# Four buffers of scales, and GpSimd's chain of scales no longer ordered behind VectorE's products

## What was changed

The scales get four buffers instead of two, indexed by the group modulo 4, and the readers follow. GpSimd's chain no longer waits for VectorE's products of the step, waits for the router's weights of one pair earlier, and for TensorE's and ScalarE's readings of the scales two groups earlier. The order of GpSimd's instructions is the same: chain, product, clearing, next chain; the clearing still waits for the products.

```diff
-    ...; rs = S("b_rs", [128, 2, 12])
+    ...; rs = S("b_rs", [128, 4, 12])
...
-                e.matmul(X[:, 0:4], rev[:, :], rs[:, (G + 7) % 2, 0:4], ...).then_inc(scale_turned, 1)
+                e.matmul(X[:, 0:4], rev[:, :], rs[:, (G + 7) % 4, 0:4], ...).then_inc(scale_turned, 1)
...
-                                     scale=rs[:, (G + LAG + 1) % 2, 8 + r:9 + r])
+                                     scale=rs[:, (G + LAG + 1) % 4, 8 + r:9 + r])
...
-                v, n = q % 2, R_STEPS * q + 1
+                v, n, z = q % 2, R_STEPS * q + 1, q % 2 * 2
...
-                                    rs[:, :, 4:8, None].to_broadcast([128, 2, 4, 8]), ALU.mult).then_inc(r_step, 1)
+                                    rs[:, z:z + 2, 4:8, None].to_broadcast([128, 2, 4, 8]), ALU.mult).then_inc(r_step, 1)
...
-                                    rr[:, v, 0, :].rearrange("p (g r) -> p g r", g=2), rs[:, :, 4:8], ALU.mult
+                                    rr[:, v, 0, :].rearrange("p (g r) -> p g r", g=2), rs[:, z:z + 2, 4:8], ALU.mult
...
-                w.wait_ge(p_ready, min(G, NG) // 2)
-                w.wait_ge(z_ready, min(G - 3, NG))
+                w.wait_ge(p_ready, (min(G, NG) - 2) // 2)
...
-                w.wait_ge(scale_turned, min(G - 8, NG))
-                w.wait_ge(tn3_ready, min(G - LAG - 2, NG))
-                e.tensor_tensor(rs[:, u, c], ss[:, u, 2, c], k["mhalf"][:, c], ALU.pow).then_inc(scaled, 1)
+                w.wait_ge(scale_turned, min(G - 10, NG))
+                w.wait_ge(tn3_ready, min(G - LAG - 4, NG))
+                e.tensor_tensor(rs[:, G % 4, c], ss[:, u, 2, c], k["mhalf"][:, c], ALU.pow).then_inc(scaled, 1)
...
-                    e.tensor_tensor(pp[:, G // 2 % 2, u, 32:36], ss[:, u, 2, 4:8], rs[:, u, 4:8], ALU.mult).then_inc(std_ready, 1)
+                    e.tensor_tensor(pp[:, G // 2 % 2, u, 32:36], ss[:, u, 2, 4:8], rs[:, G % 4, 4:8], ALU.mult).then_inc(std_ready, 1)
```

More of the change, by code:

```diff
@@ L1027, in phase_bc @@
     x1 = S("b_x1", [128, NX1, 4, 128]); P = S("b_P", [128, NPB, 4, 8, 128]); xf = S("b_xf", [128, NU, 4, 128])
-    st = S("b_st", [128, 2, 12, 6]); ss = S("b_ss", [128, 2, 3, 12]); rs = S("b_rs", [128, 2, 12])
+    st = S("b_st", [128, 2, 12, 6]); ss = S("b_ss", [128, 2, 3, 12]); rs = S("b_rs", [128, 4, 12])
     lr = S("b_lr", [128, NLR, 4, 9]); lg = S("b_lg", [128, 2, 8, 8]); mx = S("b_mx", [128, 2, 8, 8])
@@ L1112, in tensor @@
                 w.wait_ge(scaled, G + 8)
-                e.matmul(X[:, 0:4], rev[:, :], rs[:, (G + 7) % 2, 0:4], start=True, stop=True).then_inc(scale_turned, 1)
+                e.matmul(X[:, 0:4], rev[:, :], rs[:, (G + 7) % 4, 0:4], start=True, stop=True).then_inc(scale_turned, 1)
             elif stage == "experts":
```

## The computation

```python
def _ln_t(v, eps=1e-5):                  # over the 128 channels of a token
    m = jnp.mean(v, axis=-1, keepdims=True)
    s = jnp.var(v, axis=-1, keepdims=True)
    return (v - m) / jnp.sqrt(s + eps)   # _ln_c: the same over channels, eps=1e-6

x = x + _L0_conv_ref(_ln_c(x), ...)      # deformable convolution
t = _to_tokens(x)
t = t + _L0_ffn_ref(_ln_t(t), ...)       # 8 experts, softmax router, best 2 mixed
x = _from_tokens(t, x)
x = x + _L1_conv_ref(_ln_c(x), ...)      # fft2, mix of channels, ifft2, real part
t = _to_tokens(x)
t = t + _L1_ffn_ref(_ln_t(t), ...)       # 64 experts, each takes its best 8 tokens

def _L0_ffn_ref(x, router_w, router_b, expert_w, expert_b):
    router_probs = jax.nn.softmax(x @ router_w + router_b, axis=-1)
    top_p, top_i = jax.lax.top_k(router_probs, 2)
    top_p = top_p / jnp.sum(top_p, axis=-1, keepdims=True)
    expert_out = jnp.einsum('bnd,edc->bnec', x, expert_w) + expert_b
    gathered = jnp.take_along_axis(expert_out, top_i[..., None], axis=2)
    return jnp.einsum('bnk,bnkc->bnc', top_p, gathered)
```

## Where the time went without the edit

| what | before |
|---|---|
| time, median of 3 runs | 3716.45 us (3716.29 to 3724.53) |
| the profiled execution: its own time, span of its trace | 3721.06 us, 3719.3 us |
| busy over the span: TensorE, VectorE, ScalarE, GpSimd | 93%, 76%, 47%, 55% |
| granted TensorE clock, mean | 0.952 of full speed |

### Its profile

How to read it: one execution, slowest core, us unless ns; L and a number is a source line. 1 busy time by engine, 2 the same in 40 slices (tenths; PEclk the granted TensorE clock), 3 DMA queues, 4 the chain that set the end, 5 groups by cost and what they waited for, 6 DMA issues and landing times. The chain is left out here.

```text
span 3719.3 us, 89516 instructions
## 1 busy us (share of the span) xinstructions
PE 3471.8 (93%) x30679; PEld 2278.8 (61%) x30679; DVE 2835.3 (76%) x8858; ACT 1759.2 (47%) x5333; POOL 2049.9 (55%) x3060
## 2 busy tenths in 40 slices
PE   5999999999999999999987999999999999995668
PEld 4776777777777776777754555555555555553445
DVE  4777777777777767777637999999999999996534
ACT  3444444444444444444411555555555555555234
POOL 4666656666566665666524556665566556654210
PEclk7999999999999999999988999999999999997855
DMA  5555555555555555555526887888788878884689
GB/s 117 130 125 133 125 119 129 125 133 126 118 129 125 132 126 117 126 127 122 113 66 236 295 301 278 292 297 300 280 289 301 295 285 289 312 319 163 241 338 395
DMA packets 665753, 750.30 MB, mean 202 GB/s; under 512 B 104801, under 2 KB 531937, under 8 KB 648914
## 3 DMA queue, kind: packets, MB, share of 16 engines
q1 hardware_dynamic: 559826, 670.61, 58.1%
q10 hardware_dynamic: 104448, 71.85, 6.4%
q0 software_dynamic: 1024, 2.10, 0.2%
HBM read 552.36 MB, written 181.50 MB: 197 GB/s over the span
## 5 line engine op out<-in xcount | busy, mean ns | idle before, releaser
L421 PE MATMUL a_sb<-a_sr,wcv 128*128 128x512 f32 (+3 forms) x2820 | 1052.0, 515 | 0.8 <-DVE a_xo L557 0.8
L403 PEld LDWEIGHTS a_sb<-a_tt,a_win 32*128 32x128 f32 x19008 | 642.9, 187 | 124.2 <-issue 124.0
L421 PEld LDWEIGHTS a_sb<-a_sr,wcv 128*128 128x128 f32 x2820 | 492.9, 190 | 335.0 <-issue 289.9
L403 PE MATMUL a_sb<-a_tt,a_win 32*128 32x144 f32 (+1 forms) x19008 | 661.8, 292 | 25.8 <-ACT a_yr L462 7.4
L1231 DVE TENSOR_TENSOR b_P<-b_P,b_x 128x1024 f32<-128x1024 f32 x512 | 604.1, 1210 | 8.4 <-DMA b_P<-pd 8.2
L480 ACT COPY a_sr<-a_sb 128x432 f32<-128x432 f32 (+14 forms) x1172 | 363.7, 389 | 395.6 <-PE a_sb L403 395.6
L509 DVE COPY a_sr<-a_sb 128x432 f32<-128x432 f32 (+14 forms) x1172 | 419.7, 414 | 137.2 <-PE a_sb L403 127.5
L1121 PE MATMUL b_z<-b_P,b_ew 128*128 128x512 f32 x1024 | 472.6, 604 | 0.0
L435 ACT ACTIVATE a_tn<-a_sb,a_rs 128x128 f32<-128x128 f32 x512 | 192.8, 457 | 582.5 <-POOL a_rs L574 582.5
L1118 PE MATMUL b_z<-b_P,b_ew 128*128 128x512 f32 x1024 | 466.3, 599 | 0.0
L550 DVE STREAM_TRANSPOSE a_tt<-a_sx 128x576 f32<-128x576 f32 x520 | 402.2, 774 | 16.8 <-POOL a_sx L582 8.1
(11 more groups left out here) (188 smaller groups left out, 5348.9 us busy)
## 6 DMA issues: line engine op xcount, KB each, us to landing
b_P<-pd SPq DMA_DIRECT2D x128, 2048.0 KB, 8.7
a_win<-xtp SPq DMA_DIRECT2D x2144, 36.0 KB
a_xin<-in_x SPq DMA_DIRECT2D x128, 256.0 KB, 3.2
xtp<-a_tn ACTq DMA_DIRECT2D x128, 256.0 KB, 4.7
x1d<-a_xo SPq DMA_DIRECT2D x128, 256.0 KB, 4.1
b_x<-x1d SPq DMA_DIRECT2D x128, 256.0 KB
x2d<-b_xa SPq DMA_DIRECT2D x128, 256.0 KB, 3.8
pw<-x3d SPq DMA_DIRECT2D x128, 256.0 KB, 6.6
```

The source lines that it names most:

```text
L403: t = e.matmul(d[:, 0:3 * m_, t0:3, NU_ * i:NU_ * i + nx], win[32 * q:32 * q + 32, half_of(Q, j) % NWH, NWIN // 3 * h + i, :], m, start=(j ...
L421: t = e.matmul(ob[:, r:r + m, :], k["wcv"][:, 3 * (2 - kr) + kx, :], rows[:, :, t_, :], start=(t_ == 0 and r == 0), stop=(t_ == 8))
```

## A guess before measuring

VectorE was taken to set the pace before the change and TensorE to bind after it. 0.4 us for each of some 62 pairs, 25 us, off 3716.5 gave 3691.5 us; predicted 3692 us, range 3682 to 3713.

## Measured

Run time stayed within half a per cent, down by 0.36%.

| | before | changed |
|---|---|---|
| time, median of 7 runs each | 3721.56 us (3715.92 to 3724.53) | 3705.99 us (3698.48 to 3710.84) |
| ratio, with its 95% interval | 1 | 0.9964 (0.9954 to 0.9975) |
| span of the profiled execution | 3719.3 us | 3709.0 us |
| VectorE busy in the span | 2835.3 us | 2836.7 us |
| GpSimd busy in the span | 2049.9 us | 2217.7 us |

The kernel became faster by 0.36%, by the ratio 13.4 us of 3721.56 (the medians stand 15.6 us apart); 25 us had been forecast. From line 1356 on, the changed kernel's lines carry a number one lower than before (the chain's first operation, L1361 before, is L1360 now).

What follows compares the result with a forecast made beforehand.

Steps and rivals of the forecast that it cites:

- VectorE sets the pace, held up by 0.62 us per pair by GpSimd's scales: At the head of each pair step: VectorE's one regular wait, 0.62 us for GpSimd's scales (31.8 us in 51 waits).
- The chain's first operation will be held by the products, but ahead of the clearing, so the scales come 0.6 us sooner: Before the pair step: GpSimd's first scales operation ends with VectorE's products, ahead of the clearing; scales about 0.6 us earlier.
- TensorE then binds, and nothing more can be won: In a pair of 21.8 us: TensorE's idle time, 0.47 us, is the most that can be won.
- 0.4 us for each of some 62 pairs, 25 us in all: Gain over the kernel's pairs: 0.4 us each, 25 us in all, taking 3716.5 us to 3691.5 us.
- Some is given back as short GpSimd operations meet VectorE's products: In the pair step: GpSimd operations of about 0.2 us meet VectorE's products and return some gain; no separate size given.

## Looking back

### Why the prediction missed the size

**VectorE sets the pace, held up by 0.62 us per pair by GpSimd's scales.** Right. In 1200 us of the phase that wait fell from 31.8 us to 1.2 us, and the typical pair of groups from 21.89 to 21.36 us. The scales still release the pair step, 0.03 us ahead of it, but VectorE stands for under 0.1 us there.

**The chain's first operation will be held by the products, but ahead of the clearing, so the scales come 0.6 us sooner.** Right as to what happens: it was held 4.43 us beside four products of 4.63 us and was done 0.06 us after them, where it had been done 0.69 us after them. The clearing was only half of it. In the kernel before, with the clearing alone moved out of the way, the pair took 21.64 us: 0.25 us belongs to the clearing and the rest, 0.28 us, by difference, to the first operation's early start.

**TensorE then binds, and nothing more can be won.** Not shown, and not what cost the time. That TensorE's wait ahead of the turning of the weights ends with VectorE's work follows from the kernel, as its row names no releaser. The typical pair won 0.53 us, a little more than the 0.47 us that TensorE's idle time was said to allow, and in most pairs no wait of TensorE ahead of the turning is listed any more; but the pair step was still released by the scales, and no run shows how much faster TensorE could have gone. The limit that was met was the way of the router's weights from one pair step to the next: turn, copy, write to DRAM, spread to all partitions by DMA, before VectorE's first product of the pair step can read them. Its room shrank with the pair, from 13.97 to 13.41 us, and the way took 13.0 us in the median and up to 17.2.

**0.4 us for each of some 62 pairs, 25 us in all.** This is the step that failed. The rhythm gave more, 0.53 us over 57 steady pairs, 30.2 us. The sum had no term for the weights' way, though that wait stood already in the trace before, 2.4 us in those 57 pairs. It grew to 18.8 us there, and makes up 16.5 of the 19.7 us that those pairs gave back. 10.5 us were left, and 2.8 us more were won while the pipeline filled: 13.3 us. The two profiled executions stand 10.3 us apart, as the rest of the span was 3.0 us longer behind the change; by the ratio of all runs it is 13.4 us.

**Some is given back as short GpSimd operations meet VectorE's products.** Wrong as to where: VectorE's busy time rose by 1.4 us in all, and a product of the pair step took 1.22 us in both kernels.

So the main cause of the measured outcome is this: the change removed nearly all of the wait for the scales, and more than half of what that won was lost again in waits for the spread weights. It is shown by a run: the changed kernel with nothing but the write of the weights moved ahead of a load and a store in SyncE's list took 3689.26 us, 0.9908 of before, with 1.0 us of those waits in the 57 pairs instead of 18.8, and these pairs together took 1.0 us more than 57 times 21.36 us. The same move in the kernel before, where the scales set the pace, brought 0.12%.

The late landings came about in two ways in the trace of the changed kernel. Of the four longest waits of the 57 pairs (2.1 to 3.6 us), two came with a spread of over 10 us, while 3.3 and 3.4 MB passed through all DMA engines instead of the usual 2.4, and two with a write that took 4.9 and 5.3 us to land instead of 2.9. What stays open is why the landings were late in just these pairs, and how the early write's win divides between going out 1.6 us sooner and landing 1.4 us sooner; no run took these apart.

### What to carry to other kernels

When a wait leaves a pipeline's period, every way that goes from one period to the next loses as much room: before summing the gain, list those ways with their slack, and give the DMA legs their slowest landings, not their medians. A wait that the trace shows only now and then, 8 us in a whole phase here, can be the sign of a way with hardly any slack left. A small transfer that others wait for belongs ahead of large loads and stores in the issuing engine's list; here that was worth 16.7 us once the way was short of room, and 2.8 us where it was not. An earlier issue need not land as much earlier: here the spread left 2.4 us sooner and took 2.1 us longer.

### What the runs showed of the hardware

A GpSimd operation that reads SBUF stood still beside VectorE's products of two SBUF operands for as long as these followed each other without a gap: 4.43 us for an operation of 0.22 us. A clearing, which only writes, took its usual 0.51 to 0.52 us in the middle of a product. The Trainium skill, "SBUF — State Buffer", section "Who interferes with whom", states that a VectorE instruction with two SBUF inputs contends with a GpSimd instruction that reads SBUF, not with one that only writes it; the trace agrees, with these numbers.

The reverse did not show. The power of 2.27 us on GpSimd, the last operation of the chain of scales, began at 2512.70, and a product of VectorE began at 2513.53, within its span, and took the same 1.22 us as the one that started at 2508.74. All 63 products that began inside a power in the changed kernel took 1.22 to 1.23 us. The Trainium skill, "SBUF — State Buffer", section "SBUF: two separate sides", states that of two such instructions the one that starts first has the shared ports for the whole instruction and the other waits; for this operation the measurement differs, as far as a GpSimd span can be trusted.

The 64 KB write of the weights landed in 1.5 us (median) when it was issued ahead of a load and a store of 256 KB each, and in 2.9 us behind them.

The 2048 KB spread that the pair step waits for landed in 7.4 us (median) while 2.4 MB passed through all DMA engines, and in 9.5 us while 3.3 MB passed.
